# Cross-attention with layer norm: normalise steps moved up a unit, x of the third batch added by DVE, second query projection ahead of the look

### What does this kernel compute?

```python
def attention(q, k, v, wq, wk, wv, wo, gamma, beta, mask):    # q = x, k = v = ctx
    # 32 batches, 256 queries, 256 keys, D = 256, H = 16 heads, HD = 16, float32
    qs = (q @ wq).reshape(Bq, Lq, H, HD).transpose(0, 2, 1, 3)
    ks_ = (k @ wk).reshape(Bq, Lk, H, HD).transpose(0, 2, 1, 3)
    vs = (v @ wv).reshape(Bq, Lk, H, HD).transpose(0, 2, 1, 3)
    scores = jnp.einsum('bhqd,bhkd->bhqk', qs, ks_) / jnp.sqrt(jnp.float32(HD))
    scores = jnp.where(mask[:, None, :, :], -jnp.inf, scores)
    attn_w = jax.nn.softmax(scores, axis=-1)
    attn = jnp.einsum('bhqk,bhkd->bhqd', attn_w, vs)
    attn = attn.transpose(0, 2, 1, 3).reshape(Bq, Lq, H * HD)
    out = attn @ wo + q
    mu = jnp.mean(out, axis=-1, keepdims=True)
    var = jnp.mean((out - mu) ** 2, axis=-1, keepdims=True)
    return (out - mu) / jnp.sqrt(var + EPS) * gamma + beta
```

### What was edited?

Five parts. (1) ScalarE normalises batches 0 and 1 in units 5 and 6 instead of 6 and 7. (2) x of batch 2 is no longer added on TensorE by a product with the identity; DVE adds it (`residual`) when it copies the projection from PSUM to SBUF, and residual and moments of batch 2 stand ahead of the quotients of unit 6. (3) The two small steps ahead of the power move from DVE to GpSimd. (4) GpSimd takes the power of the last batch between its two passes over batch 2. (5) At the front, the second query projection stands ahead of the look's transpose, ScalarE rounds one half of it, and projection and copies around unit 0 are split in halves and put around the turn and the copy of the second maximum. The product of the last batch, centred, stays in PSUM.

```diff
--- before.py
+++ after.py
@@ -107,7 +107,7 @@
         rough = sb("rough", [P, S])
 
         attn = [sb(f"attn{b}", [P, NG, S]) for b in range(B)]
-        z = [sb(f"z{n}", [P, QT, D]) for n in range(B - 2)]
+        z = [sb(f"z{n}", [P, QT, D]) for n in range(B - 1)]
         stats = [sb(f"stats{b}", [P, QT, 6]) for b in range(B)]
         moments = [sb(f"moments{b}", [P, QT, 2]) for b in range(B)]
         neg_mean = [sb(f"neg_mean{b}", [P, QT]) for b in range(B - 1)]
@@ -133,8 +133,6 @@
 
             if b == LAST:
                 return (mx[:, 1, 0:D], sc[:, 0, 0:D])[t]
-            if b == LAST - 1:
-                return p_p[:, t * D:(t + 1) * D]
             return z[b][:, t, :]
 
 
@@ -199,7 +197,7 @@
         K_AT, V_AT = 0, 2
         Q_AT = {1: 2, 3: 3}
         OUT_AT = {4: 0, 5: 1}
-        NORMAL_AT = {6: 0, 7: 1}
+        NORMAL_AT = {5: 0, 6: 1}
         AHEAD_AT = UNITS - 2
 
         block = ctx.enter_context(nc.Block())
@@ -348,6 +346,10 @@
             def rest(blocks):
                 def power(b):
 
+                    pool.wait_ge(s_moments, QT * (b + 1))
+                    if b != LAST:
+                        pool.tensor_scalar(neg_mean[b][:, :], moments[b][:, :, 0], -1.0, None, ALU.mult)
+                    pool.tensor_scalar(var_eps[b][:, :], moments[b][:, :, 1], EPS, None, ALU.add).then_inc(s_var, 1)
                     pool.wait_ge(s_var, b + 1)
                     pool.tensor_tensor(rstd[b][:, :], var_eps[b][:, :], neg_half[:, :].to_broadcast([P, QT]),
                                        ALU.pow).then_inc(s_rstd, 1)
@@ -356,12 +358,14 @@
                         pool.tensor_tensor(shift[b][:, :], neg_mean[b][:, :], rstd[b][:, :], ALU.mult).then_inc(s_shift, 1)
                         pool.wait_ge(s_shift, b + 1)
 
-                def affine(b):
+                def times_gamma(b):
                     pool.wait_ge(s_affine, 32)
                     pool.wait_ge(s_normal, QT * (b + 1))
                     pool.tensor_tensor(y[b][:, :, :], y[b][:, :, :],
                                        gamma_sb[:, :].unsqueeze(1).to_broadcast([P, QT, D]), ALU.mult).then_inc(s_scaled, 1)
                     pool.wait_ge(s_scaled, b + 1)
+
+                def plus_beta(b):
                     pool.tensor_tensor(y[b][:, :, :], y[b][:, :, :],
                                        beta_sb[:, :].unsqueeze(1).to_broadcast([P, QT, D]), ALU.add).then_inc(s_y_early, 1)
                     pool.wait_ge(s_y_early, b + 1)
@@ -385,12 +389,12 @@
                     spread_hi(b, blocks)
                     pair_keys(b, blocks)
                     add_mask(b)
-                power(0)
-                affine(0)
-                for b in range(1, LAST):
+                for b in range(LAST):
                     power(b)
-                    affine(b)
-                power(LAST)
+                    times_gamma(b)
+                    if b == LAST - 1:
+                        power(LAST)
+                    plus_beta(b)
 
             take_way(pool, rest)
 
@@ -436,15 +440,16 @@
                     act.activation(q_mask[half][r, b, :, :], p_p[r, :].rearrange("p (g s) -> p g s", g=NG),
                                    ACT.Copy).then_inc(s_q_mask[b], 1)
 
-            def copy_v(blocks, n, p):
+            def copy_v(blocks, n, p, bs=range(PB)):
                 act.wait_ge(s_v_proj, count(blocks, n, p))
                 act.wait_ge(s_v_zero, n + 1)
-                for b in range(p * PB, (p + 1) * PB):
+                for b in [p * PB + i for i in bs]:
                     for half in range(2):
                         last = act.activation(
                             v_pair[HALF[half], n, b, :, half * HD:(half + 1) * HD],
                             value_bank(n, p)[HALF[b % PB], 0:D].rearrange("p (j h d) -> p j h d", h=2, d=HD)[:, :, half, :], ACT.Copy)
-                last.then_inc(s_v_copied, 1)
+                if PB - 1 in bs:
+                    last.then_inc(s_v_copied, 1)
 
             def copy_max(u, extra=0):
 
@@ -468,6 +473,7 @@
             act.wait_ge(s_strip_first, 64)
             act.activation(mask_add[:, 0, :, 0, :], m_strip[:, 0, :, 0, :], ACT.Copy, scale=-2 * BIG).then_inc(s_mask_add[0], 1)
             copy_max(0)
+            round_q(1, [1])
             exps(0)
 
             def rest(blocks):
@@ -501,9 +507,10 @@
                         mask_rows(3, range(2))
 
                 if blocks == 1:
+                    copy_v(blocks, 0, 0, [0])
                     copy_max(1)
+                    copy_v(blocks, 0, 0, [1])
                     beside(0)
-                    copy_v(blocks, 0, 0)
                     for u in range(1, UNITS):
                         if u >= 2:
                             act.wait_ge(s_weighed, u - 1)
@@ -600,8 +607,7 @@
             dve.tensor_reduce(least_all[:, :], p_w[0:1, 0:P], AX.X, ALU.min).then_inc(s_look, 1)
             dve.wait_ge(s_look, 2)
             dve.tensor_scalar(one_block[:, :], least_all[:, :], TRUE_PAIR, None, ALU.is_ge).then_inc(s_one_block, 1)
-            for half in range(2):
-                round_q(1, half)
+            round_q(1, 0)
             copy_q(1)
             own_max(1)
 
@@ -652,20 +658,17 @@
                     for t in range(QT):
                         dve.wait_ge(s_stats, QT * b + t + 1)
                         dve.bn_aggr(moments[b][:, t, :], stats[b][:, t, :]).then_inc(s_moments, 1)
-                    dve.wait_ge(s_moments, QT * (b + 1))
-                    if b != LAST:
-                        dve.tensor_scalar(neg_mean[b][:, :], moments[b][:, :, 0], -1.0, None, ALU.mult)
-                    dve.tensor_scalar(var_eps[b][:, :], moments[b][:, :, 1], EPS, None, ALU.add).then_inc(s_var, 1)
 
                 def centre(t):
                     dve.wait_ge(s_affine, 32)
-                    dve.scalar_tensor_tensor(y[LAST][:, t, :], z_of(LAST, t), moments[LAST][:, t, 0:1], gamma_sb[:, :],
+                    dve.wait_ge(s_moments, QT * LAST + t + 1)
+                    dve.scalar_tensor_tensor(z_of(LAST, t), z_of(LAST, t), moments[LAST][:, t, 0:1], gamma_sb[:, :],
                                              ALU.subtract, ALU.mult).then_inc(s_centred, 1)
 
                 def scale(t):
                     dve.wait_ge(s_centred, t + 1)
                     dve.wait_ge(s_rstd, B)
-                    dve.scalar_tensor_tensor(y[LAST][:, t, :], y[LAST][:, t, :], rstd[LAST][:, t:t + 1], beta_sb[:, :],
+                    dve.scalar_tensor_tensor(y[LAST][:, t, :], z_of(LAST, t), rstd[LAST][:, t:t + 1], beta_sb[:, :],
                                              ALU.mult, ALU.add).then_inc(s_y, 1)
 
                 def take_projected(u):
@@ -683,14 +686,17 @@
                         if u + 1 < UNITS:
                             own_max(u + 1)
                         take_projected(u - 1)
+                        if u == UNITS - 1:
+                            residual(LAST - 1)
+                            moments_of(LAST - 1)
                         quotients(u - 1)
-                    moments_of(LAST - 1)
                 else:
                     for u in range(UNITS):
                         maxima(u)
                         take_projected(u - 1)
                         if u < UNITS - 1:
                             quotients(u)
+                    residual(LAST - 1)
                     moments_of(LAST - 1)
                 quotients(UNITS - 1, QT)
                 moments_of(LAST)
@@ -714,7 +720,7 @@
 
             idle_turns(WARM)
 
-            def project_k(blocks, n, p):
+            def project_k(blocks, n, p, gs=range(NG)):
                 i = count(blocks, n, p)
                 pe.wait_ge(s_ctx[n][p], 16)
                 pe.wait_ge(s_wk, 16)
@@ -725,11 +731,12 @@
                 elif i > 1:
                     pe.wait_ge(s_kT, i - 1)
                     pe.wait_ge(s_v_copied, 1)
-                for g in range(NG):
+                for g in gs:
                     for t in range(DT):
                         last = pe.matmul(key_bank(n, p)[:, g * P:(g + 1) * P], wk_sb[:, t, g * P:(g + 1) * P], cT[:, n, p, t, :],
                                          start=(t == 0), stop=(t == DT - 1))
-                last.then_inc(s_k_proj, 1)
+                if NG - 1 in gs:
+                    last.then_inc(s_k_proj, 1)
 
             def project_v(blocks, n, p):
                 i = count(blocks, n, p)
@@ -811,11 +818,11 @@
             idle_turns(FILL)
             project_q(0, 1)
             max_first(0)
+            project_q(1, 1)
             pe.wait_ge(s_const, N_MAIN)
             pe.wait_ge(s_kT, 1)
             pe.wait_ge(s_look, 1)
             pe.transpose(p_w[0:1, 0:P], least_row[:, :], ident[:, :]).then_inc(s_look_turned, 1)
-            project_q(1, 1)
             turn_max(0, 0)
             scores(0, 0, 1)
             max_first(1)
@@ -880,22 +887,19 @@
                 def out_project_ahead():
 
                     b = LAST - 1
```

(12 more changed lines are left out.)

### Where does the old version spend its time?

How to read it: one execution, slowest core, us unless ns; L and a number is a source line. 1 busy time by engine, 2 the same in 40 slices (tenths; PEclk the granted TensorE clock), 3 DMA queues, 4 the chain that set the end, 5 groups by cost and what they waited for, 6 DMA issues and landing times.

```text
span 63.5 us, 1295 instructions; the slowest of 8 cores (62.0 to 63.5 us)
## 1 busy us (share of the span) xinstructions
PE 50.0 (79%) x449; PEld 36.2 (57%) x449; DVE 40.4 (64%) x87; ACT 30.9 (49%) x61; POOL 29.9 (47%) x39
## 2 busy tenths in 40 slices
PE   2999995799979999999999999999999845400000
PEld 2778983578955885776866867858665514000000
DVE  4880197959996269490593699799400996791500
ACT  5900326416186858999779039049466900600000
POOL 4200099999399869860000000500497399299000
PEclk9999999999999999999999999999999999555555
DMA  0769889699771300000000000000002101300530
GB/s 0 206 136 316 228 230 318 150 285 187 264 230 39 104 0 0 0 0 10 0 0 0 5 5 0 10 0 0 0 0 95 70 0 54 132 0 12 203 123 8
DMA packets 3978, 5.43 MB, mean 86 GB/s; under 512 B 768, under 2 KB 2048, under 8 KB 3968
## 3 DMA queue, kind: packets, MB, share of 16 engines
q1 hardware_dynamic: 3968, 5.31, 29.4%
HBM read 4.26 MB, written 1.05 MB: 84 GB/s over the span
## 4 chain that ended last, share of the span: by engine, by line
PE 73%; DVE 13%; POOL 3%; issue 2%; ACT 2%; DVEq 0%; POOLq 0%
PE p_w L861 11%; PE p_p L761 11%; PE mx L713 10%; PE sc L801 8%; PE mx L778 6%; PE p_p L876 5%; PE mx L787 4%; PE sc L804 3%; DVE var_eps L658 2%; POOL y L365 2%; DVE attn L637 2%; DVE stats L651 2%; PE p_p L898 2%; DVE least_row L597 2%; PE sc L807 1%
## 5 line engine op out<-in xcount | busy, mean ns | idle before, releaser
L461 ACT ACTIVATE probs<-sc 128x1024 f32<-128x1024 f32 x8 | 8.2, 1024 | 7.8 <-PE sc L807 7.8
L296 POOL TENSOR_TENSOR k_hi<-kT,head_rows 64x512 fp32r<-64x512 f32 x7 | 7.7, 1100 | 6.6 <-ACT kT L427 5.7
L584 DVE TENSOR_REDUCE neg_max<-mx 128x16 f32<-128x1024 f32 x8 | 9.8, 1223 | 1.3 <-PE mx L778 1.3
L631 DVE TENSOR_TENSOR miss<-p_w,guess 128x256 f32<-128x256 f32 x7 | 3.0, 423 | 9.7 <-ACT guess L485 9.7
L352 POOL TENSOR_TENSOR rstd<-var_eps,neg_half 128x2 f32<-128x2 f32 x4 | 3.0, 740 | 12.0 <-DVE var_eps L658 11.8
L761 PE MATMUL p_p<-xT,wq_sb 128*128 128x256 f32 x32 | 7.6, 382 | 0.0
L778 PE MATMUL mx<-k_hi,q_mask 128*128 128x256 f32 x32 | 6.2, 314 | 1.3 <-DVE q_mask L567 0.8
L362 POOL TENSOR_TENSOR y<-y,gamma_sb 128x512 f32<-128x512 f32 x3 | 3.8, 1266 | 7.1 <-ACT y L490 7.1
L713 PE MATMUL mx<-neg_max 128*128 128x256 f32 x16 | 6.2, 556 | 1.2 <-DVE neg_max L541 1.2
L761 PEld LDWEIGHTS p_p<-xT,wq_sb 128*128 128x128 f32 x32 | 5.8, 190 | 0.7
L778 PEld LDWEIGHTS mx<-k_hi,q_mask 128*128 128x128 f32 x32 | 4.5, 189 | 2.7 <-ACT max_rows L456 1.3
(11 more groups left out here) (98 smaller groups left out, 93.3 us busy)
## 6 DMA issues: line engine op xcount, KB each, us to landing
xT<-x_t SPq DMA_DIRECT2D x4, 256.0 KB, 5.3
x_in<-x SPq DMA_DIRECT2D x4, 256.0 KB, 7.0
out<-y SPq DMA_DIRECT2D x3, 256.0 KB, 2.3
cT<-ctx_t SPq DMA_DIRECT2D x2, 128.0 KB, 3.0
wk_sb<-wk SPq DMA_DIRECT2D x1, 256.0 KB, 2.8
wq_sb<-wq SPq DMA_DIRECT2D x1, 256.0 KB, 4.6
wv_sb<-wv SPq DMA_DIRECT2D x1, 256.0 KB, 3.8
wo_sb<-wo SPq DMA_DIRECT2D x1, 256.0 KB, 4.5
```

The source lines that it names most:

```text
L296: return pool.tensor_tensor(to, keys[r, :, b % PB, :].unsqueeze(2).to_broadcast([r.stop - r.start, NG, HH, BK]), head_rows[r, :].unsqueeze ...
L461: act.activation(probs[n % 2][:, :, :], sc[:, :, 0:S], ACT.Exp, scale=SCALE).then_inc(s_exp, 1)
L584: dve.tensor_reduce(neg_max[n % 2][:, :, :, 0], mx[:, :, :].rearrange("p t (h c) -> p t h c", c=BK), AX.X, ALU.max, negate=True).then_inc( ...
```

### What were the times without the change?

| | before |
|---|---|
| median of 3 runs | 65.79 us (65.63 to 65.87) |
| profiled execution | 65.31 us, span of its slowest core 63.5 us |
| spans of the 8 cores | 62.0 to 63.5 us |
| TensorE busy | 50.0 us, 79% of the span |
| VectorE (DVE) busy | 40.4 us, 64% |
| ScalarE (ACT) busy | 30.9 us, 49% |
| GpSimd (POOL) busy | 29.9 us, 47% |
| chain that ended last, by engine | PE 73%; DVE 13%; POOL 3% |

### What was predicted before the run?

TensorE was taken to set the pace in the middle, a chain through DVE, TensorE, DVE and GpSimd the tail. Gains 0.4 + 0 + 1.3 + 2.0 - 1.1 = 2.6 us gave 63.2 us, range 62.1 to 64.4 us.

### Did it help?

New time over old: 0.9525, so faster.

The changed kernel takes 62.73 us (median of 4 runs, 62.47 to 63.49) against 65.83 us (65.63 to 66.17) for the kernel before: a ratio of 0.9525, 95% interval 0.9472 to 0.9578. The slowest core's span goes from 63.5 to 61.0 us. The profiled execution itself took 62.83 us. Ratios and their intervals are taken from fast runs alone and medians from all runs, so the two can differ by some tenths of a microsecond.

The account below looks back on a forecast made before the run.

Parts of the forecast that it names:

- Front: Start of the kernel: second query projection starts about 0.45 us earlier, roundings shared by DVE and ScalarE; counted as 0.4 us gained.
- Unit 6: Matmuls adding x of batch 2 leave TensorE (0.87 us), but the last exponential starts a microsecond later; gain zero.
- Last quotients: Tail: normalise no longer delays the last guess, batch 2's statistics are done during DVE's wait; quotients start 1.3 us earlier.
- Power sooner after the last moments: Tail: var_eps becomes a short GpSimd step, addition of beta goes behind the last power; about 2 us sooner after the moments.
- Stores: End: the store of batch 2 issues just ahead of the last two in the same queue, taking back about 1.1 us.

### Why was the prediction right, and where it was not?

62.73 us was measured, where 63.2 us (62.1 to 64.4 us) was predicted; the ratio is 0.9525 (0.9472 to 0.9578). The direction and the size came out, but the path on which the prediction counted the tail did not set the end. It followed the last moments, through DVE and TensorE, and took GpSimd's last steps as what hangs behind them; the end was set by GpSimd's own list. That the number is so near is in part luck.

**The main cause.** In both kernels GpSimd's list sets the end: power, times gamma, plus beta, batch after batch, with a normalise of ScalarE in the middle of batches 0 to 2. Before, normalise of batch 1 started at 49.03 us, behind the last exponential and a guess, so the power of batch 2 started at 52.98 us and the last one at 57.98 us. After, that normalise started at 46.86 us and the two powers at 51.47 and 55.41 us. With the changed kernel's normalise steps put back by one unit the time was 65.38 us against 65.37 us before: the whole gain hangs on them. They don't make it alone. The kernel before with nothing but this move took 63.92 us against 65.68 us, because the power of batch 2 then waited 1.70 us for its statistics; and the changed kernel with the statistics of batch 2 back behind the quotients took 64.47 us. So the gain, about 3 us, needs the earlier normalise and the earlier statistics; the move of the normalise steps alone makes 1.8 us by the medians and 2.3 us by the ratio. No kernel with these two parts and nothing else was run.

**Front, predicted 0.4 us.** Right in kind; counted from the first rounding of a query the second exponential comes 0.60 us earlier (10.01 against 9.41 us). It was read from the traces and not tried by itself.

**Unit 6, predicted to gain nothing from taking x of batch 2 off TensorE, with the last exponential a microsecond later.** Right. From the first rounding of a query that exponential starts at 46.18 - 9.87 = 36.31 us before and 47.86 - 10.57 = 37.29 us after. With x of batch 2 added on TensorE again the kernel took 62.50 us: the 0.87 us taken from TensorE are worth nothing, as ScalarE is held by normalise of batch 1.

**Last quotients, predicted 1.3 us earlier.** This term was mis-sized. They start at 51.57 us before and 51.12 us after; from the first rounding that is 41.70 and 40.55 us, 1.15 us, and 0.60 of it is the front. That leaves 0.55 us where 1.3 us was counted. What the statistics freed on DVE is there (from the quotients of unit 6 to those of unit 7 it is 2.50 us before and 1.51 us after), but the later exponential holds back the guess that the quotients of unit 6 wait for: it comes 0.16 us earlier where the front had given 0.60. Nor did this path set the end: the last moments were there at 55.33 us before and 54.07 us after, and the last power started 2.65 and 1.34 us behind them.

**Power sooner after the last moments, predicted 2.0 us: DVE's step for variance plus epsilon (var_eps), 1.22 us long, becomes a short one on GpSimd, and the addition of beta goes behind the last power.** It came 1.31 us sooner, and half of the reason failed. In the kernel before var_eps ended at 56.6 us and GpSimd was busy with its own two passes until 57.9 us, so the length of var_eps cost nothing. Two cores of that kernel show it: there var_eps took 0.17 us, and the last power came as long after the power of batch 2 as on the others, 5.01 to 5.02 us. What got shorter is GpSimd's way from power to power, 5.00 to 3.94 us, as the addition of beta stands behind the last power. That and the power of batch 2, 2.21 us earlier (43.11 against 40.90 us from the first rounding), make the 3.27 us by which the last power comes earlier. The prediction had 3.7 us for it (0.4, 1.3 and 2.0 us), by the other path; that is where luck came in.

**Stores, predicted to take back 1.1 us.** Right, 1.13 us. The last power comes 48.11 - 44.84 = 3.27 us earlier, the last stores 49.43 - 47.29 = 2.14 us, since they now queue behind the store of batch 2, which waits for beta. That is why the order of beta and power matters so little: with the last power behind the addition of beta again, the last stores waited for the last power instead and issued 0.22 us later, and the kernel took 63.06 us.

**What the sum lacked.** The terms add up to 2.6 us at the issue of the last stores, and 2.14 us were found. Some 0.6 us more of the 3.1 us comes from behind that issue, and the remaining 0.4 us is not accounted for. From the issue to the end of the span it took 3.0 to 4.2 us over the cores before, 3.5 on the mean, and 2.8 to 3.3 us after, 3.0 on the mean. The last store landed 3.4 us after its issue on the slowest core before and 2.4 us after the change:

```profile
DMA to landing us min/median/max: 2.0/2.7/3.4
```

```profile
DMA to landing us min/median/max: 2.1/2.2/2.4
```

The first line is the last two stores of the kernel before, the second those of the changed one, both on core 1. Why they land sooner was not settled. The three kernels with the small steps on DVE (before, before with normalise moved, changed with the steps put back) have means of 3.5 to 3.6 us, the five with the steps on GpSimd 2.9 to 3.1 us, but nothing in the traces ties the two. So part of the measured gain has no known cause.

### What carries over to other kernels?

An engine at 50% busy can set the end: follow its list through the last stages, and see what each item waits for and what stands behind it. A step that releases such a list can be worth moving ahead even when it delays the busiest engine by a microsecond, as here, and it pays in full only when the list's other inputs are early too. A chain read from a profile names the event that came last; ask the program whether the next step waits for it at all. Before pricing a reorder of the last steps, ask in which order the stores leave; a result that is ready early gains nothing behind a store that waits.

### What did the runs show of the hardware?

Two kinds of DVE operation that started beside a running pass of GpSimd lasted until that pass was over. In the changed kernel with the small steps on DVE a step of 128x2 elements that takes 0.16 to 0.17 us alone started at 48.56 us, 0.24 us behind a GpSimd pass, and ended at 49.61 us, the pass at 49.59 us. In the kernel before var_eps ended at 56.59 us, the pass over gamma at 56.57 us. And the last step of the quotients, which reads two operands from SBUF, took 1.58 us for its two halves beside such a pass in the kernel with normalise put back, the first half ending 0.15 us behind the pass. In the changed kernel the two halves took 0.49 us, though they began while GpSimd was taking a power of 128x2 elements. Steps that read one of their operands from PSUM kept their 0.41 us beside a pass. The Trainium skill, page "SBUF — State Buffer", section "SBUF: two separate sides", says that GpSimd and certain DVE operations, those in a two-port mode and those with two SBUF inputs, take one pair of ports in turns, each for its whole instruction. By that rule, the traces agree for the step with two SBUF operands beside a pass and for the steps that read PSUM. Beside the short power they don't, as nothing was held there. Whether the 128x2 step runs in a two-port mode no trace shows.

TensorE's granted clock fell to the lower of its two levels (1.2 GHz) near the end of both kernels. On core 1 of the kernel before TensorE had been idle from 51.5 to 53.1 us, the clock fell at 53.7 us, and the two matmuls of the last projection's second half took 1.01 us instead of 0.59. After the change they ran at the upper level. On two cores of the kernel before they did so too, and their last power came at the same place in the list: 5.01 to 5.02 us behind the one of batch 2, against 5.00 to 5.01 us on the others. So this clock cost nothing here.
